# A gated delta-rule layer: the base inverse of each chunk turned by a transposing DMA, with new orders of all queues

## The chip, the cores and the metric

The kernel runs on one core of a Trainium2 chip. What is measured is the device time of one execution in microseconds, as the median of three runs. Next to it stands one execution taken by the hardware profiler, from which all rows in this text come. TensorE (PE) multiplies matrices into PSUM banks, VectorE (DVE), ScalarE (ACT) and GpSimd (POOL) work elementwise, SyncE (SP) only issues DMAs. Each engine takes its instructions in the order in which they are written, and waits at an instruction until its semaphores are reached.

## What is computed

A layer with a feed-forward part, a gated delta-rule attention and the feed-forward part again, on x of 8 x 512 x 256. The attention has 16 heads of width 128; queries, keys and values go through a causal convolution of four taps and a SiLU.

```python
def step(St, inp):
    q_, k_, v_, a_, b_ = inp
    sk = jnp.einsum('bhij,bhj->bhi', St, k_)
    err = sk - v_
    Sn = a_[..., None, None] * St - b_[..., None, None] * err[..., None] * k_[..., None, :]
    o_ = jnp.einsum('bhij,bhj->bhi', Sn, q_)
    return (Sn, o_)
...
o = (o - mu) * jax.lax.rsqrt(var + 1e-05) * ln_w + ln_b
g = jax.nn.sigmoid(x @ Wg).reshape(B, S, NH, D)
o = (o * g).reshape(B, S, NH * D)
return o @ Wo
```

and around it

```python
x = x + 0.5 * _L0_ffn_ref(_layernorm(x, axis=-1), ...)
x = x + _L0_attn_ref(_layernorm(x, axis=-1), ...)
x = x + 0.5 * _L0_ffn_ref(_layernorm(x, axis=-1), ...)
```

## The kernel before

The recurrence is computed in chunks of 128 positions. Four heads (`U`) go together, so there are 4 groups of heads x 8 batch rows = 32 sequences (`SEQ`), each of 4 chunks (`NC`), 128 chunks or steps (`STEPS`) in all. A first phase holds the first feed-forward part and the preparation of the weights; the steps of the attention begin while it runs out. The last feed-forward part begins while the last steps run.

For a chunk t the work is this. `project` makes three tiles of keys, queries or values and one of the gate; ScalarE (`acc`) and VectorE (`tap`) convolve them, ScalarE applies the SiLU. `key_high`, `key_low`, `query_high` and `query_low` split keys and queries into two f16 halves. `gram_k` and `gram_q` multiply keys with keys and queries. The scan `decays` (L1812, VectorE) makes the decays of the chunk from `diag`, which GpSimd writes in `strengths` (L1303). `system` (L1821) and `mixing` multiply the two products by the decays. GpSimd takes the identity off (`system16`, L1318) and masks the result to blocks of two by two (`first_inverse`, L1330): this is the base inverse, held transposed in `tt16`. `t16` is the same matrix not transposed. In before, TensorE turns it with four matmuls against the identity (L3686) and ScalarE copies it from the bank to SBUF (L2816).

Six levels then double the blocks until the inverse is whole: `level_a` (L3699) and `level_b` (L3711, L3713) on TensorE, a mask on VectorE (L1842), a copy on ScalarE (L2833, the last one L2827). Level 0 needs `t16` and `tt16`. Then `first_solution`, `check_solution`, `residual` (L1852), `correction`, `corrected` (L1859) solve; `read` (L3808, L3809) makes the output, `w_decayed`, `w_high`, `w_low` (L1377) and `update` (L3791 to L3793) the new state with the keys turned by a DMA (`turn_k`). The output is normed (`statistics`, `root`, `normed`), turned (`out_turned`), shifted (`affine`, L2867), multiplied by the gate (`gated`, L1415), split into halves (`high`, `low`, L1422) and multiplied by the output weights (`output`, L3845). A first chunk has no `scaled_k`, `scaled_q`, `state_k`; a last chunk has no `w_low` and `update`.

Matrices of the inverse (`am16`, `tt16`, `t16`) and the banks of the levels are there twice, by t % 2. `diag`, `decay`, `prod`, `k16`, `q16` are there once.

The order of the work is written out by hand for the first nine and the last fourteen steps; between them stands `for s in range(9, STEPS - 14): step(s)` on each engine, and `step(s)` lists what the engine does in that step, for chunks s - 4 to s + 3. Nothing else sets the order. GpSimd's step before is

```python
system16(s - 1)
first_inverse(s - 1)
w_low(s - 3)
scaled_k(s - 2)
low(s - 4)
root(s - 3)
system_low(s - 1)
scaled_q(s - 2)
key_low(s)
gated(s - 3)
strengths(s + 1)
query_low(s)
```

Here `tt16` of chunk t is free for `first_inverse` once `correction` of t - 2 is done. SyncE holds the only queue of the DMAs: in each step a key transpose, a load of the cumulative decays, a load of the decay rows for the next scan, and in some steps weights.

## Time and profile before

| | us |
|---|---|
| median of three runs (lowest, highest) | 2295.71 (2295.01, 2296.26) |
| the profiled execution | 2296.41 |
| its span, first to last instruction | 2294.7 |
| TensorE busy | 2217.0 |
| VectorE busy | 2035.9 |
| ScalarE busy | 2036.0 |
| GpSimd busy | 2006.2 |

The profiled execution is 0.7 us above the median, 1.7 us of it lie outside the span. Busy time is the time in which at least one instruction of the engine runs. A matmul's record is longer than the spacing to the next one, so the busy time of TensorE counts the tails too. The granted clock of TensorE was 0.996 of full speed on the mean. The chain of waits, followed back from the last instruction, has TensorE for 70% of the span, ScalarE for 10, GpSimd for 9, VectorE for 5, and 5 in which nothing that the profile shows was waited for.

### The profile page before, as it was taken

The page shows a single profiled execution, that of the slowest core. Times are in us where ns is not written, and L with a number is a line of the kernel's source. Part 1 is how long each engine was busy: PE and PEld are TensorE (multiplying, and loading weights), DVE is VectorE, ACT ScalarE, POOL GpSimd, SP SyncE. Part 2 cuts the span into 40 slices and gives each one's busy share as a digit, 9 for nine tenths or more (in the row PEclk, how much of TensorE's full clock was granted, in tenths as well). Part 3 has the DMA queues.
Part 4 walks back from the last instruction along what each step waited for, and adds up shares of the span by engine and source line. Part 5 has one row for each costly group of instructions (what it writes and reads, how often), then busy time and mean ns, then how long its engine had stood idle before and what let it go on. Part 6 is the DMA issues. An engine that isn't in the chain of part 4 may idle for free.

```text
span 2294.7 us, 67026 instructions
## 1 busy us (share of the span) xinstructions
PE 2217.0 (97%) x25520; PEld 1665.0 (73%) x25520; DVE 2035.9 (89%) x4475; ACT 2036.0 (89%) x4212; POOL 2006.2 (87%) x2095
## 2 busy tenths in 40 slices
PE   4999999999999999999999999999999999999999
PEld 2555677777777777777777777777777777777765
DVE  8888999999999999999999999999999999998644
ACT  3876899999999999999999999999999999899765
POOL 4875789999999999999999999999999999988875
PEclk8999999999999999999999999999999999999999
DMA  5352112222231222112322122212322232212101
GB/s 139 123 155 71 41 44 43 48 48 48 57 70 44 57 48 48 42 40 48 84 48 50 45 48 48 48 42 59 66 57 48 48 64 43 48 43 43 22 29 47
DMA packets 174238, 128.94 MB, mean 56 GB/s; under 512 B 122848, under 2 KB 135136, under 8 KB 173792
## 3 DMA queue, kind: packets, MB, share of 16 engines
q1 hardware_dynamic: 173920, 124.66, 24.0%
q8 instruction: 205, 3.36, 0.6%
q14 instruction: 113, 0.93, 0.1%
HBM read 85.69 MB, written 13.77 MB: 43 GB/s over the span
## 4 chain that ended last, share of the span: by engine, by line
PE 70%; ACT 10%; POOL 9%; DVE 5%; issue 5%; DMA 0%; SPq 0%; POOLq 0%; ACTq 0%; DVEq 0%
PE bank L3878 19%; PE bank L3845 5%; PE bank L3738 4%; PE bank L3809 4%; PE bank L3808 4%; PE bank L3947 3%; PE bank L3699 3%; PE bank L3713 3%; POOL k_narrow L1415 3%; PE bank L3711 2%; PE bank L831 2%; PE bank L3822 2%; PE bank L3985 2%; ACT k_wide L2833 2%; PE bank L3728 2%
## 5 line engine op out<-in xcount | busy, mean ns | idle before, releaser
L1915 DVE SCALAR_TENSOR_TENSOR k_rows<-bank,k_prm,k_rows 128x511 f32<-128x511 f32 (+2 forms) x1152 | 850.8, 740 | 9.8 <-ACT k_rows L2715 3.9
L3878 PE MATMUL bank<-k_z,k_kqv 128*128 128x512 f16 x2304 | 635.4, 380 | 5.5 <-DVE k_rows L1915 4.3
L2833 ACT ACTIVATE k_wide<-bank 128x512 f16<-128x512 f32 x640 | 386.1, 604 | 76.8 <-PE bank L3713 76.2
L1842 DVE TENSOR_TENSOR k_y<-bank,k_masks 128x256 f16<-128x256 f32 x768 | 317.9, 415 | 14.5 <-PE bank L3699 13.5
L1415 POOL TENSOR_TENSOR k_narrow<-k_narrow,k_rows 128x512 f32<-128x512 f32 x128 | 247.3, 1932 | 86.1 <-ACT k_narrow L2867 85.8
L2715 ACT ACTIVATE k_rows<-bank,k_prm 128x512 f32<-128x512 f32 x384 | 299.9, 781 | 18.6 <-PE bank L3878 18.1
L3713 PE MATMUL bank<-k_wide,k_y 128*128 128x64 f16 x3072 | 271.2, 193 | 0.2
L3713 PEld LDWEIGHTS bank<-k_wide,k_y 128*128 128x128 f16 x3072 | 206.6, 98 | 42.1 <-DVE k_y L1842 1.7
L3711 PE MATMUL bank<-k_y,k_wide 128*128 128x64 f16 x2560 | 236.1, 193 | 0.9 <-DVE k_y L1842 0.7
L3699 PEld LDWEIGHTS bank<-k_wide 128*128 128x128 f16 x3072 | 167.5, 98 | 93.5 <-ACT k_wide L2833 77.0
L3878 PEld LDWEIGHTS bank<-k_z,k_kqv 128*128 128x128 f16 x2304 | 175.7, 98 | 80.8 <-issue 7.1
L2725 ACT ACTIVATE k_rows<-k_rows 128x512 f32<-128x512 f32 x384 | 229.2, 629 | 0.4 <-DVE k_rows L1915 0.4
L3699 PE MATMUL bank<-k_wide 128*128 128x64 f16 x3072 | 215.1, 193 | 4.8 <-ACT k_wide L2833 1.7
L3711 PEld LDWEIGHTS bank<-k_y,k_wide 128*128 128x128 f16 x2560 | 190.8, 98 | 26.5 <-DVE k_y L1842 8.7
L3878 PE MATMUL bank<-k_z,k_gate 128*128 128x512 f16 x768 | 207.3, 378 | 0.0
L2857 ACT ACTIVATE k_narrow<-bank,a_shift,a_rstd 128x128 f32<-128x128 f32 x512 | 192.6, 466 | 2.2 <-POOL a_shift L1388 1.5
L3845 PE MATMUL bank<-k_wo,k_solve 128*128 128x256 f16 x1536 | 188.4, 272 | 0.8 <-DVE k_narrow L1871 0.7
L3809 PE MATMUL bank<-k_solve,k_wide 128*128 128x128 f32 x1024 | 182.7, 275 | 0.1
L1318 POOL TENSOR_TENSOR k_wide<-k_solve,k_ident 128x512 f16<-128x512 f32 x128 | 163.3, 1275 | 9.4 <-DVE k_solve L1821 8.8
L1812 DVE TENSOR_TENSOR_SCAN a_prod<-a_decay,k_diag 128x516 f32<-128x516 f32 x128 | 159.9, 1250 | 0.4 <-issue 0.2
L1396 POOL TENSOR_TENSOR a_k<-k_rows,a_k 128x512 f16<-128x512 f32 x128 | 149.7, 1170 | 10.9 <-ACT a_k L2761 10.9
L1330 POOL TENSOR_TENSOR k_wide<-k_wide,k_mask0t 128x512 f16<-128x512 f16 x128 | 149.2, 1166 | 9.8 <-PE bank L3782 0.4
(176 smaller groups left out, 6790.1 us busy)
## 6 DMA issues: line engine op xcount, KB each, us to landing
a_decay<-decay_rows SPq DMA_DIRECT2D x128, 258.0 KB, 3.7
k_solve<-cumulative_rows SPq DMA_DIRECT2D x96, 258.0 KB, 3.7
weight_pairs<-k_wide SPq DMA_DIRECT2D x15, 512.0 KB, 2.9
k_kqv<-weight_pairs SPq DMA_DIRECT2D x9, 512.0 KB, 3.9
stream<-in_L_attn_x SPq DMA_DIRECT2D x8, 512.0 KB, 7.5
out<-stream SPq DMA_DIRECT2D x7, 512.0 KB, 2.9
k_rows<-in_L_attn_Wk SPq DMA_DIRECT2D x4, 512.0 KB, 4.7
k_rows<-in_L_attn_Wq SPq DMA_DIRECT2D x4, 512.0 KB, 4.7
```

The source lines that it names most:

```text
L1415: nc.gpsimd.tensor_tensor(oa[:, :, :], oa[:, :, :], gb[:, n % 2, :, c * C:(c + 1) * C], ALU.mult).then_inc(m["pool_og"], 1)
L1842: nc.vector.tensor_tensor(even(y16[:, j], mb), bank[LEV[par]][:, 0:U * C // 2].rearrange("p (u b m) -> p u b m", u=U, m=mb), masks[:, j].r ...
L1915: nc.vector.scalar_tensor_tensor(out=dst[:, d:S], in0=bank[PJ[j % 2]][:, 0:S - d], scalar=prm[:, i, U * (n // B) + u, TAPS - 1 - d:TAPS - ...
L2715: nc.scalar.activation((kb, qb, vb)[i][:, n % 2, u], bank[PJ[j % 2]][:, :], ACT.Identity, bias=prm[:, i, h, TAPS:], scale=prm[:, i, h, TAP ...
L2725: nc.scalar.activation(dst, dst, ACT.Silu).then_inc(m[f"act_silu{j}"], 1)
L2833: nc.scalar.activation(both, bank[LEV[par]][:, :].rearrange("p (two b m) -> p two b m", two=2, m=mb), ACT.Copy).then_inc(m[f"act_lev{par}" ...
L3699: mm = pe.matmul(at_half(LEV[par], 0, u), am16[:, par, u], halves(t16[par][:, u], mb, 0), start=True, stop=True)
L3711: pe.matmul(at_half(LEV[par], 0, u), tt16[par][:, u], halves(y16[:, j, u], mb, 0), start=True, stop=True)
L3713: mm = pe.matmul(at_half(LEV[par], half, u), y16[:, j, u], halves(tt16[par][:, u], mb, 1), start=True, stop=True)
L3809: mm = pe.matmul(units(OUT)[:, u], mix[:, t % 2, u], wv[:, u], start=not c, stop=True)
L3845: mm = pe.matmul(bank[SUM][:, 0:H], o[:, u], wo16[:, wh, u], start=(u == 0 and wh == 0 and o is oh), stop=(u == U - 1 and wh == 1))
L3878: mm = pe.matmul(bank[PJ[j % 2]][:, :], wt, z16[:, zh, k, cols], start=(x == 0), stop=(x == 5))
```

## The change

`first_inverse` of TensorE and of ScalarE are gone, with their two semaphores. In their place SyncE issues a transposing DMA from `tt16` to `t16` for each chunk, `turn_base`, once GpSimd has written `tt16` and the last `level_a` of the chunk two before has read `t16`. `level_a(t, 0)` waits for it. The orders of all engines, in `step` and where they are written out, are new.

```diff
-        dma="decay cum pairs kt",
-        pe="gram0 gram1 l0 y0 y1 t0 t1 vt kz w0 aw corr ot o upd wo pj0 pj1 pj2 pj3",
+        dma="decay cum pairs kt base0 base1",
+        pe="gram0 gram1 y0 y1 t0 t1 vt kz w0 aw corr ot o upd wo pj0 pj1 pj2 pj3",
...
+        def turn_base(t):
+
+            if not known(t):
+                return
+            par = t % 2
+            sp.wait_ge(m["pool_tt"], t + 1)
+            need(sp, m[f"pe_y{par}"], NL * (t // 2))
+            sp.dma_start(t16[par], tt16[par].rearrange("p u c -> p (u c)"), transpose=True)\
+                .then_inc(m[f"dma_base{par}"], 16)
...
         def step(s):
             turn_k(s + 2)
             load_cum(s + 1)
+            turn_base(s + 2)
             load_decay(s + 3)
...
         def step(s):
+            gated(s - 4)
             system16(s - 1)
+            query_low(s - 1)
             first_inverse(s - 1)
+            scaled_k(s - 2)
             w_low(s - 3)
-            scaled_k(s - 2)
             low(s - 4)
             root(s - 3)
+            strengths(s)
+            key_low(s)
+            scaled_q(s - 2)
             system_low(s - 1)
-            scaled_q(s - 2)
-            key_low(s)
-            gated(s - 3)
-            strengths(s + 1)
-            query_low(s)
...
         def step(s):
+            decays(s - 1)
+            tap(s + 1, 2, 3)
+            system(s - 1)
             residual(s - 3)
             level(s - 2, 2)
-            system(s - 1)
             corrected(s - 3)
...
             output(s - 4)
-            tap(s + 2, 2, 3)
             level(s - 1, 1)
-            decays(s)
...
-        def first_inverse(t):
-            if not known(t):
-                return
-            act.wait_ge(m["pe_l0"], t + 1)
-            nc.scalar.activation(t16[t % 2], units(LEV[t % 2]), ACT.Copy).then_inc(m["act_t0"], 1)
...
         def step(s):
-            affine(s - 3)
-            first_solution(s - 2)
-            silu(s + 2, 1)
+            query_high(s)
             level(s - 1, 1)
-            query_high(s)
+            silu(s + 2, 2)
             gate(s + 2)
+            high(s - 3)
             acc(s + 3, 0)
             level(s - 1, 2)
             w_decayed(s - 2)
             w_high(s - 2)
-            high(s - 3)
             acc(s + 3, 1)
-            one(s + 2)
             level(s - 1, 3)
             silu(s + 3, 0)
-            silu(s + 2, 2)
             key_high(s + 1)
-            first_inverse(s)
+            row_ends(s)
+            one(s + 2)
+            state_ends(s - 1)
             acc(s + 3, 2)
             level(s - 1, 4)
             normed(s - 2)
             level(s, 0)
-            state_ends(s - 1)
             right_side(s - 1)
             level(s - 1, 5)
-            row_ends(s)
+            affine(s - 2)
+            silu(s + 3, 1)
+            first_solution(s - 1)
...
-            need(pe, m[f"act_lev{par}"], NL * (t // 2))
-            for u in range(U):
-                mm = pe.matmul(units(LEV[par])[:, u], tt16[par][:, u], ident16[:, :], start=True, stop=True)
-            mm.then_inc(m["pe_l0"], 1)
...
             if j == 0:
-                pe.wait_ge(m["act_t0"], t + 1)
+                pe.wait_ge(m[f"dma_base{par}"], 16 * (t // 2 + 1))
+                need(pe, m[f"act_lev{par}"], NL * (t // 2))
...
         def step(s):
-            level_b(s - 1, 0)
+            state_k(s - 2)
+            out_turned(s - 3)
+            level_b(s - 2, 5)
+            level_a(s - 1, 1)
             project(s + 2, 3, 0)
             project(s + 2, 3, 1)
-            level_b(s - 2, 5)
-            out_turned(s - 3)
-            level_a(s - 1, 1)
+            level_b(s - 1, 1)
+            first_solution(s - 2)
+            gram_k(s)
             project(s + 2, 3, 2)
...
+            level_a(s - 1, 4)
             update(s - 2)
-            first_inverse(s)
-            level_a(s - 1, 4)
             project(s + 3, 2, 2)
```

The first place is GpSimd in a step of the loop. Before, from the low half of the system (L1340) on to w's low half (L1377):

```order
L1340 TENSOR_TENSOR k_wide<-k_solve,k_wide 128x512
L1368 TENSOR_TENSOR k_narrow<-k_rows,k_solve 128x512
L1396 TENSOR_TENSOR a_k<-k_rows,a_k 128x512
L1415 TENSOR_TENSOR k_narrow<-k_narrow,k_rows 128x512
L1303 TENSOR_TENSOR k_diag<-k_ident,k_bcol 128x4x128
L1405 TENSOR_TENSOR a_q<-k_rows,a_q 128x512
L1318 TENSOR_TENSOR k_wide<-k_solve,k_ident 128x512
L1330 TENSOR_TENSOR k_wide<-k_wide,k_mask0t 128x512
L1377 TENSOR_TENSOR k_wide<-k_wide 128x512
```

After, the same engine from the scaled queries (L1402, before L1368) on; L1374 was L1340, L1449 the gating multiply L1415, L1352 was L1318, L1439 was L1405, L1364 the mask L1330, L1388 the scaled keys, L1411 was L1377:

```order
L1402 TENSOR_TENSOR k_narrow<-k_rows,k_solve 128x512
L1374 TENSOR_TENSOR k_wide<-k_solve,k_wide 128x512
L1449 TENSOR_TENSOR k_narrow<-k_narrow,k_rows 128x512
L1352 TENSOR_TENSOR k_wide<-k_solve,k_ident 128x512
L1439 TENSOR_TENSOR a_q<-k_rows,a_q 128x512
L1364 TENSOR_TENSOR k_wide<-k_wide,k_mask0t 128x512
L1388 TENSOR_TENSOR k_narrow<-k_rows,k_solve 128x512
L1411 TENSOR_TENSOR k_wide<-k_wide 128x512
```

The gating multiply stood behind the key's low half and ahead of the strengths; now it stands between the low half of the system and the first multiply of the next system. The query's low half has come between that one and the mask, and the scaled keys ahead of w's low half.

The second place is VectorE around the scan, with the mask of level 1 (L1842) ahead of it. Before:

```order
L1842 TENSOR_TENSOR k_y<-bank,k_masks 128x64x4
L1812 SCALAR_TENSOR_TENSOR a_prod<-a_decay,k_diag 128x516
L1852 TENSOR_TENSOR k_solve<-bank,k_solve 128x512
L1842 TENSOR_TENSOR k_y<-bank,k_masks 128x32x8
L1821 TENSOR_TENSOR k_solve<-bank,a_prod 128x512
L1859 TENSOR_TENSOR k_solve<-k_solve,bank 128x512
L1915 SCALAR_TENSOR_TENSOR k_rows<-bank,k_prm,k_rows 128x511
```

After; L1876 was L1842, L1846 the scan L1812, L1949 a tap (L1915), L1855 the system L1821, L1886 the residual L1852, L1893 was L1859:

```order
L1876 TENSOR_TENSOR k_y<-bank,k_masks 128x64x4
L1846 SCALAR_TENSOR_TENSOR a_prod<-a_decay,k_diag 128x516
L1949 SCALAR_TENSOR_TENSOR k_rows<-bank,k_prm,k_rows 128x509
L1855 TENSOR_TENSOR k_solve<-bank,a_prod 128x512
L1886 TENSOR_TENSOR k_solve<-bank,k_solve 128x512
L1876 TENSOR_TENSOR k_y<-bank,k_masks 128x32x8
L1893 TENSOR_TENSOR k_solve<-k_solve,bank 128x512
```

Behind the scan stood the residual; now a tap and the system stand there.

The third place is TensorE between the state update and the values' transposes. Before, the last matmul of the update, the base and `level_a(s - 1, 4)` stood ahead of a projection:

```order
L3793 MATMUL bank<-k_wide,a_kt 128x128
L3686 MATMUL bank<-k_ident,k_wide 128x128 x4
L3699 MATMUL bank<-k_wide 128x64 x4
L3878 MATMUL bank<-k_z,k_kqv 128x512 x2
L3728 MATMUL bank<-k_ident,k_rows 128x128 x4
L3738 MATMUL bank<-k_narrow 128x128 x4
```

After; L3777 was L3793, L3862 was L3878, L3712 was L3728, L3695 and L3697 were L3711 and L3713:

```order
L3777 MATMUL bank<-k_wide,a_kt 128x128
L3862 MATMUL bank<-k_z,k_kqv 128x512 x2
L3712 MATMUL bank<-k_ident,k_rows 128x128 x4
L3695 MATMUL bank<-k_y,k_wide 128x64
L3697 MATMUL bank<-k_wide,k_y 128x64
```

The base is gone, and level a 4 stands ahead of the update.

## Rows read from the trace of the kernel before

**Rows 1.** The page's first part: busy us, share of the span, instructions.

```profile
PE 2217.0 (97%) x25520; PEld 1665.0 (73%) x25520; DVE 2035.9 (89%) x4475; ACT 2036.0 (89%) x4212; POOL 2006.2 (87%) x2095
```

**Rows 2.** Timeline: the scan, a system multiply, a tap, and five gating multiplies (start us, us).

```profile
1003.66 1.22 DVE L1812 TENSOR_TENSOR_SCAN a_prod<-a_decay,k_diag 128x516 f32<-128x516 f32 x1
...
1003.84 2.10 POOL L1415 TENSOR_TENSOR k_narrow<-k_narrow,k_rows 128x512 f32<-128x512 f32 x1 [0.50 <-ACT k_narrow L2867]
...
1006.52 0.69 DVE L1821 TENSOR_TENSOR k_solve<-bank,a_prod 128x512 f32<-128x512 f32 x1 [0.20 <-PE bank L3639]
...
1007.73 0.74 DVE L1915 SCALAR_TENSOR_TENSOR k_rows<-bank,k_prm,k_rows 128x511 f32<-128x511 f32 x1
...
1019.43 2.10 POOL L1415 TENSOR_TENSOR k_narrow<-k_narrow,k_rows 128x512 f32<-128x512 f32 x1 [0.47 <-ACT k_narrow L2867]
...
1033.28 2.04 POOL L1415 TENSOR_TENSOR k_narrow<-k_narrow,k_rows 128x512 f32<-128x512 f32 x1 [1.66 <-ACT k_narrow L2867]
...
1048.68 1.83 POOL L1415 TENSOR_TENSOR k_narrow<-k_narrow,k_rows 128x512 f32<-128x512 f32 x1 [0.35 <-ACT k_narrow L2867]
...
1064.05 2.11 POOL L1415 TENSOR_TENSOR k_narrow<-k_narrow,k_rows 128x512 f32<-128x512 f32 x1 [0.51 <-ACT k_narrow L2867]
```

**Rows 3.** Windows, one cycle: busy of PE, PEld, DVE, ACT, POOL (instructions), clock, DMA.

```profile
1003.84:1064.07 60.23, 59.40 (x742) 46.24 (x741) 55.68 (x126) 56.73 (x121) 55.88 (x58) 1.00 0.20 46
```

**Rows 4.** The chain of waits through TensorE: start us, us, engine, tile, line, count.

```profile
1008.35 0.22 PE bank L3808 x2
...
1011.04 0.86 PE bank L3878 x4
...
1012.63 0.22 PE bank L3686 x4
...
1013.41 0.44 PE bank L3728 x4
...
1015.30 0.12 PE bank L3699 x4
1015.42 1.31 PE bank L3845 x12
```

**Rows 5.** The chain of waits where it leaves TensorE, some 15 us later.

```profile
1028.15 0.49 ACT k_wide L2816
...
1033.28 2.02 POOL k_narrow L1415
...
1039.87 1.17 POOL k_wide L1377
...
1041.17 0.22 PE bank L3791
```

**Rows 6.** Timeline of GpSimd: gating multiply alone, system, mask, a key's low half.

```profile
265.24 1.28 POOL L1415 TENSOR_TENSOR k_narrow<-k_narrow,k_rows 128x512 f32<-128x512 f32 x1
...
1008.01 1.28 POOL L1318 TENSOR_TENSOR k_wide<-k_solve,k_ident 128x512 f16<-128x512 f32 x1
1009.37 1.16 POOL L1330 TENSOR_TENSOR k_wide<-k_wide,k_mask0t 128x512 f16<-128x512 f16 x1
...
1017.80 1.16 POOL L1396 TENSOR_TENSOR a_k<-k_rows,a_k 128x512 f16<-128x512 f32 x1
```

**Rows 7.** Timeline near the start, where the gating multiply begins before the scan.

```profile
309.42 1.27 POOL L1415 TENSOR_TENSOR k_narrow<-k_narrow,k_rows 128x512 f32<-128x512 f32 x1
309.86 1.92 DVE L1812 TENSOR_TENSOR_SCAN a_prod<-a_decay,k_diag 128x516 f32<-128x516 f32 x1
```

**Rows 8.** DMA issues: tiles, queue, kind, count, KB, median us to landing.

```profile
a_kt<-a_k SPq DMA_TRANSPOSE x96, 3.1
k_gate<-weight_pairs SPq DMA_DIRECT2D x3, 512.0 KB, 6.1
```

**Rows 9.** Waits from 400 to 2000 us: waiter, releaser, us, times, longest.

```profile
DVE k_solve L1852 <- PE bank L3772: 43.2, 104, 0.5
...
DVE k_solve L1821 <- PE bank L3639: 20.1, 102, 0.2
```

2411 lines of the change are left out of this document (1184 added, 1227 removed).

## The prediction

> **What bounds the kernel now.** I read the busy shares first. All four engines stand between 87 and 97% of the span [rows 1], so the view that decides is not who is busy but who waits. A sequence is four chunks, and the main loop repeats itself every four steps: the gating multiply of GpSimd starts at 1003.84, 1019.43, 1033.28, 1048.68 and 1064.05 [rows 2], that is 15.59, 13.85, 15.40 and 15.37 us, together 60.2 us a cycle. In that cycle TensorE shows 59.40 us busy, VectorE 55.68, ScalarE 56.73, GpSimd 55.88 [rows 3].
>
> TensorE's busy time holds the tails of its matmuls. What it really needs I take from its spacing where the chain of waits runs through it [rows 4]: four matmuls of 512 columns 0.86 us, twelve of 256 1.31, four of 128 0.22, four of 64 0.12, two records of an f32 product (they make one product of 128 columns) 0.22, four f32 transposes 0.44. A full step has 24 of 512 columns (5.16), 68 of 64 (2.04), 56 of 128 in f16 (3.08), 12 f32 products (2.64), 8 transposes (0.88) and the output (1.31): 15.11 us. Over four steps, without the 12 matmuls of one state update (0.66) and 8 f32 products (1.76) that a first or last chunk has not, 58.0 us. So TensorE loses 2.2 us of 60.2.
>
> Where it loses them the chain shows: it leaves TensorE at about 1026, goes through ScalarE, where the copy of the base inverse has 0.49 us of it, through the affine, the gating multiply (2.02) and four GpSimd operations, and is back on TensorE at 1041.17 [rows 5]. For 15.2 of 60.2 us ScalarE and GpSimd set the pace, for 45 us TensorE does.
>
> The gating multiply is slow because of the scan: the scan starts at 1003.66, the multiply at 1003.84, and it takes 2.10 us; without a scan beside it 1.28 [rows 2, 6]. Over the four it loses 0.82, 0.82, 0.76 and 0.55, 2.95 us a cycle. It goes the other way round too: where the multiply began first (309.42), the scan behind it took 1.92 us for 1.22 [rows 2, 7]. The Trainium skill ("SBUF — State Buffer", Who interferes with whom) says so as a rule: a VectorE operation with two SBUF inputs and a GpSimd operation that reads SBUF don't share, the later one stands still. By that rule, the trace agrees (2.10 and 1.92).
>
> **The base on TensorE.** Gone are four matmuls of 128 columns a step, 0.22 us [rows 4], 0.88 a cycle. On the chain lie those of three steps of four, 0.66 us; the fourth falls into the stretch that ScalarE and GpSimd set.
>
> **The base on ScalarE.** One activation a step goes, 0.49 us of its queue [rows 5]. Once a cycle it lies on the chain: 0.49. In the other steps ScalarE stands behind TensorE and its loss changes nothing there.
>
> **The transposing DMA.** Nothing of before shows one of 128 KB. That of the keys, 256 KB, lands 3.1 us after its issue, the slowest landing of a neighbour (the gate's weights) 6.1 us [rows 8]. I take 3.1, since form and queue are the same and the size is half. SyncE issues it behind the key transpose and the cumulative load of the same step, both due some microseconds earlier, and before the decay load, which the next scan needs a step later. Does it fit? Before, the masking multiply ends at 1010.53 [rows 6] and level 0 of the same chunk starts at 1015.30 [rows 4]. In the new order I count from the end of level b 5. The two levels, 0.12 + 0.33 us, bring the scan to +0.65; its 1.22, a tap 0.66 and the system multiply 0.6 (0.74 and 0.69 less the overlap of neighbours, [rows 2]) bring the first GpSimd multiply to +3.2; that one, the query's low half and the mask (1.35 + 1.12 + 1.13 by their spacing, [rows 6]) end at +6.8. TensorE has 11.7 us of work from that same point to level a 0. So the window is 4.9 us, of which 3.1 + 0.2 are used: 1.6 us spare, cost 0. With a 6.1 us landing it would be 1.4 us late in every step. The Trainium skill ("DMA: Bandwidth & Descriptors", Latency and other measured facts) gives 261 GB/s for a DMA transpose with a broken middle dimension; an estimate from that page is 0.5 us for these 128 KB against 1.0 for the keys. The sum would be the same by it.
>
> **GpSimd's order.** The multiply of the gate now stands right before the system multiply, which has to wait for the scan anyway; strengths moved behind the root, the scaled keys ahead of w's low half, the query's low half ahead of the mask. Does the scan stop costing? Between two gating multiplies lie 13.0 us of other work in a full step (1005.94 to 1018.96) [rows 2, 6]. Before, a full step was 13.0 + 2.10 + a wait of about 0.5. Now the end of the affine comes at +1.3 on the count above, the scan ends at +1.9, and the multiply runs to +2.9, before the system's result at +3.2: its stall costs nothing. But GpSimd can't begin its next round before the scan, tap and system are through. If it comes back-to-back, one operation is held for the scan: 13.0 + 1.2 + 1.15 = 15.35 us, against 15.59, 15.40 and 15.37. So GpSimd gains about 0.1 us a step at best where it is full; a step without scaled keys, scaled queries and low w has three operations of 1.15 less (3.4), and there GpSimd could do 12.0 but must follow TensorE. Floors of a cycle: GpSimd 3 x 15.35 + 12.0 = 58.0, TensorE 58.0 - 0.88 = 57.1. Moved but worth nothing on the chain: the affine-to-update path. It was 7.75 us (1033.28 to 1041.03, [rows 5]), and is +1.3 to +9.1, 7.8. The key operation sits in it in place of the strengths.
>
> **VectorE's order.** The scan now has a tap and the system behind it, not the residual, so the idle before the residual (43 us in 104 steps) and before the system (20 us) [rows 9] is filled. VectorE is not the bound (55.7 of 60.2), so I count 0 for it; it keeps the room for the scan's own stalls.
>
> **The sum.** 0.66 + 0.49 = 1.15 us a cycle, so 59.1, within the floors of 58.0. There are 32 sequences; the ragged ends, where the orders are written out, I count as one, so 31 x 1.15 = 36 us. First part and last feed-forward are touched only at their seams: 0. The profiled execution took 2296.4 us (span 2294.7), 0.7 above the median of the runs; 2296.4 - 36 = 2260, and I put the forecast at **2261 us**.
>
> **Rivals.**
> 1. All slack comes back: GpSimd and TensorE both run at their floor of 58.0 us. 2.2 x 31 = 69 us less, about 2227. For it: two engines lose work and the third fills its idle. Against it: steps differ by 2 us in what they need of each engine, and buffers are only one or two deep.
> 2. Only part arrives: the copy's 0.49 is eaten by the activation that moved into its place (the +1 of the gate stands now ahead of level 4), or the key operation makes w's low half late. 14 us less, 2282.
> 3. Scan and GpSimd still meet, now on the other side. GpSimd comes back-to-back, so the scan finds an operation under way and is held up to 0.7 us as at 309.86 [rows 7]; three full steps then take 13.0 + 2.5 = 15.5 us as before and the fourth keeps its 13.85. No change, 2296. For it: the scan now has no idle GpSimd ahead of it by any wait. The rule of the Trainium skill cited above ("SBUF — State Buffer", Who interferes with whom) would bring this about: whoever begins first keeps the other out for the whole instruction.
> 4. **Slower:** the base is late. If the transposing DMA lands 6.1 us after its issue, or SyncE is held by a load ahead of it by as much, level a 0 stands 1.4 us in each step at the head of TensorE's queue, and everything behind it too. TensorE has given back only 0.3 of that: 1.4 - 0.3 = 1.1 us in 124 steps, about 2430. It begins to cost from a landing of 4.7 us, and the kernel is slower than before from about 5.0.
> 5. That the change doesn't do what it says: the scan isn't apart in the code itself, since no semaphore keeps them so. That is rival 3.
>
> **How the numbers follow.** The forecast (2250 to 2274) has 0.47; rival 1 0.14; rival 2 0.14; rival 3 0.10; rival 4 0.15. The range 2226 to 2298 leaves out rival 4 and half of rival 1's lower side, about 0.2. About 0.2%, 4.6 us, is what a measurement of this kernel can tell from no change. Faster: forecast and rivals 1 and 2, 0.75; same: rival 3, 0.10; slower 0.15.
>
> **What would show it.** ScalarE has 128 activations less and TensorE 512 matmuls less. The DMA view has 128 more transposes, landing in about 3 us or less; no long wait for them stands before level a 0. The gating multiply's mean is still above 1.3 us but its idle before has shrunk; the scan's mean is above 1.25 us if rival 3 is at work. A cycle is 59.1 us. The chain of waits holds the copy no more and more of TensorE than 70%. I am wrong if GpSimd's full steps are longer than 15.6 us, or if level a 0 waits for a DMA.

## The result, and the profile after

The changed kernel takes 2302.48 us (median; 2299.85 to 2304.36 in eleven runs), the kernel before in runs of the same chips 2296.37 (2295.01 to 2298.03). The ratio is 1.0026, with a 95% interval of 1.0018 to 1.0035: slower by some 6 us, where the forecast said 35 less. The profiled execution has a span of 2300.8 us, before 2294.7.

The work that was to go is gone: 512 matmuls and 128 activations less than in [rows 1]. From the page's first part, and from its last, the transposes:

```profile
PE 2205.1 (96%) x25008; PEld 1650.6 (72%) x25008; DVE 2078.8 (90%) x4475; ACT 1998.2 (87%) x4084; POOL 1987.5 (86%) x2095
```

```profile
k_wide<-k_wide SPq DMA_TRANSPOSE x128, 2.4
a_kt<-a_k SPq DMA_TRANSPOSE x96, 3.1
```

TensorE has 11.9 us less to do, ScalarE 37.8 and GpSimd 18.7; VectorE has 42.9 more. One cycle, the answer to [rows 3], again from one gating multiply (now L1449) to the fourth after it:

```profile
1006.01:1066.23 60.22, 59.10 (x729) 45.91 (x726) 57.28 (x126) 55.66 (x117) 55.48 (x58) 1.00 0.23 56
```

It is 60.22 us long, and was 60.23. So in the steady part nothing at all has come of the change. To see where the 6 us are I cut each kernel's span at the starts of three gating multiplies, those of chunks 8, 104 and 127 (chunk 8 to chunk 104 are 24 cycles). All experiments stand in the table too; the last column but one is the median of the 24 cycles, the last one what irregular cycles add to 24 times that.

| kernel | to chunk 8 | 8 to 104 | 104 to 127 | to the end | cycle | irregular |
|---|---|---|---|---|---|---|
| before | 386.3 | 1445.4 | 350.5 | 112.5 | 60.21 | 0.4 |
| after | 388.0 | 1445.5 | 356.0 | 111.3 | 60.22 | 0.2 |
| base_dma_old_orders | 400.3 | 1454.9 | 353.5 | 112.5 | 60.25 | 8.9 |
| base_pe_new_orders | 402.9 | 1452.7 | 360.4 | 111.3 | 60.53 | 0.0 |
| short_low | 387.3 | 1433.4 | 354.2 | 111.4 | 59.69 | 0.8 |
| tap_first_wait | 389.4 | 1449.4 | 353.9 | 111.3 | 60.34 | 1.2 |
| after_short_tap | 390.9 | 1446.0 | 354.5 | 111.3 | 60.24 | 0.2 |
| before_short_tap | 384.1 | 1442.1 | 350.0 | 112.5 | 60.07 | 0.4 |
| before_short_low | 384.9 | 1445.5 | 349.6 | 112.5 | 60.22 | 0.2 |
| after_short_output | 388.6 | 1437.0 | 353.1 | 110.8 | 59.84 | 0.8 |
| mixed_base | 384.7 | 1460.3 | 352.7 | 112.6 | 60.25 | 14.3 |
| mixed_base_cover | 387.1 | 1463.8 | 354.2 | 112.5 | 60.17 | 19.8 |
| after_light | 384.9 | 1430.4 | 352.5 | 111.3 | 59.60 | 0.0 |
| before_light | 383.0 | 1427.0 | 346.3 | 112.5 | 59.46 | 0.0 |
| mixed_base_light | 383.1 | 1438.8 | 347.2 | 112.5 | 59.39 | 13.5 |
| after_light_output | 382.5 | 1401.2 | 345.4 | 110.7 | 58.38 | 0.1 |
| after_old_tail | 388.1 | 1445.9 | 354.5 | 112.5 | 60.24 | 0.1 |
| after_before_ends | 386.7 | 1445.4 | 351.7 | 112.6 | 60.23 | 0.0 |

The first column is 388.0, 388.1 and 386.7 in three kernels with the same code there (after, after_old_tail, after_before_ends), so after's 1.7 in it is little more than that. The other two numbers of after, 0.1 more in the 24 cycles and 1.2 less at the very end, leave the column between. The 5.5 us between chunk 104 and chunk 127 are where after loses its time.

**The scan.** In place of [rows 2], the timeline of after shows the scan (L1846) behind the low half of the system (L1374) on GpSimd, twice:

```profile
1004.61 1.15 POOL L1374 TENSOR_TENSOR k_wide<-k_solve,k_wide 128x512 f16<-128x512 f32 x1
1005.34 1.52 DVE L1846 TENSOR_TENSOR_SCAN a_prod<-a_decay,k_diag 128x516 f32<-128x516 f32 x1
1006.01 1.92 POOL L1449 TENSOR_TENSOR k_narrow<-k_narrow,k_rows 128x512 f32<-128x512 f32 x1 [0.24 <-ACT k_narrow L2895]
...
1049.49 1.17 POOL L1374 TENSOR_TENSOR k_wide<-k_solve,k_wide 128x512 f16<-128x512 f32 x1
1049.60 2.14 DVE L1846 TENSOR_TENSOR_SCAN a_prod<-a_decay,k_diag 128x516 f32<-128x516 f32 x1
1050.61 2.20 POOL L1449 TENSOR_TENSOR k_narrow<-k_narrow,k_rows 128x512 f32<-128x512 f32 x1
```

The scan starts at 1049.60 while L1374 runs until 1050.66, and ends at 1051.74, 1.08 us later; the gating multiply, begun at 1050.61, ends 1.07 us behind the scan. Each finishes within about 0.2 us of its own length (1.22 and 1.28) after the one before it, as by the rule of the Trainium skill ("SBUF — State Buffer", Who interferes with whom) that the prediction cited. The groups of instructions give the means, in ns, of before's scan and after's:

```profile
L1812 DVE TENSOR_TENSOR_SCAN a_prod<-a_decay,k_diag 128x516 f32<-128x516 f32 x128 | 159.9, 1250 | 0.4 <-issue 0.2
```

```profile
L1846 DVE TENSOR_TENSOR_SCAN a_prod<-a_decay,k_diag 128x516 f32<-128x516 f32 x128 | 200.3, 1565 | 0.1
```

**The chain of waits.** In [rows 4] and [rows 5] it ran on TensorE and then through ScalarE and GpSimd. In after VectorE has 13% of it (5 before), ScalarE 3 (10), GpSimd 1 (9). Here it leaves TensorE at the read and comes back to it at the output (L3829):

```profile
1012.76 0.24 PE bank L3793 x2
1013.02 0.31 DVE a_bn L1918 x2
...
1013.43 0.48 DVE a_bn L1918 x2
...
1014.48 0.37 DVE a_mv L1926 x4
...
1015.34 0.41 DVE k_y L1876
1015.75 1.04 DVE k_narrow L1905 x4
1016.79 0.14 issue
1016.93 1.47 PE bank L3829 x12
```

The output has to wait for the new state (L1905) because both use one bank. The waits of TensorE, chunk 8 to 104 or nearly so (400 to 1850 us): first before, then after.

```profile
PE bank L3791 <- POOL k_wide L1377: 12.7, 24, 0.6
```

```profile
PE bank L3862 <- DVE k_rows L1949: 8.5, 24, 0.4
PE bank L3829 <- DVE k_narrow L1905: 8.3, 48, 0.2
PE bank L3806 <- ACT k_narrow L2885: 6.9, 23, 0.3
```

Before, this view lists 0.53 us a cycle (12.7 / 24), for the low half of w. After, it lists 0.99 (23.7 / 24), in three other places, and 0.70 of it for results of VectorE. A wait for the base's DMA isn't among them. The view isn't complete: it lists no idle time of TensorE as short as 0.10 us, and where the tail of a matmul's record covers a wait it shows only the rest. That matters below.

### The profile page after: what moved, and what is told of

Its sections match the earlier page's. It is cut to its first block, busy times and chain, and to the rows that moved or that the text cites. A ratio compares the mean times of both kernels' runs of the same rounds, so it can differ in the third digit from the quotient of the medians.

```text
span 2300.8 us, 66128 instructions
## 1 busy us (share of the span) xinstructions
PE 2205.1 (96%) x25008; PEld 1650.6 (72%) x25008; DVE 2078.8 (90%) x4475; ACT 1998.2 (87%) x4084; POOL 1987.5 (86%) x2095
## 4 chain that ended last, share of the span: by engine, by line
PE 61%; DVE 13%; issue 4%; ACT 3%; POOL 1%; DMA 1%; SPq 0%; DVEq 0%; POOLq 0%; ACTq 0%
PE bank L3862 19%; PE bank L3829 6%; PE bank L3793 5%; PE bank L3792 4%; PE bank L3722 4%; PE bank L3930 3%; DVE a_bn L1918 3%; DVE a_prod L1846 3%; PE bank L3683 3%; DVE k_narrow L1905 3%; PE bank L3697 3%; PE bank L3806 2%; PE bank L3695 2%; ACT k_narrow L2885 2%; PE bank L3968 2%
## 5 line engine op out<-in xcount | busy, mean ns | idle before, releaser
L1949 DVE SCALAR_TENSOR_TENSOR k_rows<-bank,k_prm,k_rows 128x509 f32<-128x509 f32 (+2 forms) x1152 | 840.7, 739 | 12.0 <-ACT k_rows L2749 5.9
L3862 PE MATMUL bank<-k_z,k_kqv 128*128 128x512 f16 x2304 | 612.9, 379 | 14.3 <-DVE k_rows L1949 13.8
L1876 DVE TENSOR_TENSOR k_y<-bank,k_masks 128x256 f16<-128x256 f32 x768 | 319.6, 418 | 37.3 <-PE bank L3683 30.5
L1449 POOL TENSOR_TENSOR k_narrow<-k_narrow,k_rows 128x512 f32<-128x512 f32 x128 | 237.6, 1856 | 40.2 <-ACT k_narrow L2895 35.9
L3697 PE MATMUL bank<-k_wide,k_y 128*128 128x64 f16 x3072 | 270.9, 193 | 0.8 <-DVE k_y L1876 0.8
L3862 PEld LDWEIGHTS bank<-k_z,k_kqv 128*128 128x128 f16 x2304 | 185.3, 98 | 118.8 <-DVE k_rows L1949 17.2
L2759 ACT ACTIVATE k_rows<-k_rows 128x512 f32<-128x512 f32 x384 | 241.0, 631 | 9.5 <-DVE k_rows L1949 9.5
L3695 PE MATMUL bank<-k_y,k_wide 128*128 128x64 f16 x2560 | 236.6, 193 | 4.2 <-DVE k_y L1876 1.5
L3695 PEld LDWEIGHTS bank<-k_y,k_wide 128*128 128x128 f16 x2560 | 191.0, 98 | 55.3 <-DVE k_y L1876 27.0
L3697 PEld LDWEIGHTS bank<-k_wide,k_y 128*128 128x128 f16 x3072 | 206.6, 98 | 29.2 <-DVE k_y L1876 2.3
L3683 PE MATMUL bank<-k_wide 128*128 128x64 f16 x3072 | 214.0, 193 | 11.5 <-ACT k_wide L2861 10.2
L3862 PE MATMUL bank<-k_z,k_gate 128*128 128x512 f16 x768 | 208.9, 380 | 0.8 <-DVE k_rows L1949 0.7
L1846 DVE TENSOR_TENSOR_SCAN a_prod<-a_decay,k_diag 128x516 f32<-128x516 f32 x128 | 200.3, 1565 | 0.1
L1352 POOL TENSOR_TENSOR k_wide<-k_solve,k_ident 128x512 f16<-128x512 f32 x128 | 162.9, 1273 | 41.8 <-DVE k_solve L1855 41.2
L3829 PE MATMUL bank<-k_wo,k_solve 128*128 128x256 f16 x1536 | 188.3, 272 | 11.1 <-DVE k_narrow L1905 10.0
L3793 PE MATMUL bank<-k_solve,k_wide 128*128 128x128 f32 x1024 | 184.9, 277 | 0.0
L3829 PEld LDWEIGHTS bank<-k_wo,k_solve 128*128 128x128 f16 x1536 | 141.4, 97 | 34.7 <-issue 16.0
```

The lines of the kernel that those rows point to most:

```text
L1846: nc.vector.tensor_tensor_scan(prod[:, :], decay[:, :], diag[:, :, :].rearrange("p u x -> p (u x)"), 0.0, ALU.mult, ALU.add).then_inc(m["d ...
L1876: nc.vector.tensor_tensor(even(y16[:, j], mb), bank[LEV[par]][:, 0:U * C // 2].rearrange("p (u b m) -> p u b m", u=U, m=mb), masks[:, j].r ...
L1949: nc.vector.scalar_tensor_tensor(out=dst[:, d:S], in0=bank[PJ[j % 2]][:, 0:S - d], scalar=prm[:, i, U * (n // B) + u, TAPS - 1 - d:TAPS - ...
L2759: nc.scalar.activation(dst, dst, ACT.Silu).then_inc(m[f"act_silu{j}"], 1)
L3683: mm = pe.matmul(at_half(LEV[par], 0, u), am16[:, par, u], halves(t16[par][:, u], mb, 0), start=True, stop=True)
L3695: pe.matmul(at_half(LEV[par], 0, u), tt16[par][:, u], halves(y16[:, j, u], mb, 0), start=True, stop=True)
```

## Experiments

**One part at a time.** First before's orders with the base by DMA alone (the DMA issued ahead of the next decay load), and after's orders with the base by TensorE and ScalarE. Both kernels have all steps written out one by one; what is shown is where the call stands in a step of the loop.

```diff
         def step(s):
             turn_k(s + 2)
             load_cum(s + 1)
+            turn_base(s + 2)
             load_decay(s + 3)
             load_pairs(s)
```

```diff
         def step(s):
...
             update(s - 2)
+            first_inverse(s)
             project(s + 3, 2, 2)
```

> The kernel before with its old orders; only the base inverse is turned by the DMA. Theory 'the DMA is harmless and the new orders eat its gain': a cycle of four steps, 60.23 us before, loses the three matmul groups (0.66) and the copy (0.49) that lay on its chain, so 59.1, and the time is about 2260. Theory 'the DMA itself costs': level a 0 waits for the transpose, a cycle of 60.2 or more, 2296 to 2302.

> The changed kernel's new orders with the base turned by TensorE and ScalarE again. Theory 'the new orders cost': a cycle longer than after's 60.22 by 0.7 to 1.4 us, 2325 to 2345. Theory 'the DMA itself costs': shorter than after's, 2290 or less. If the bound is VectorE alone, neither the matmuls nor the copy shows: 60.2 to 60.4, about 2303 to 2308.

base_dma_old_orders: 2321.65 us, ratio 1.0109 (1.0094 to 1.0124). base_pe_new_orders: 2326.73, ratio 1.0134 (1.0119 to 1.0149). Neither half is any good alone. In the old orders a cycle stays at 60.25 us though TensorE and ScalarE lost the base; in the new orders putting it back costs 0.3 us a cycle, 7 of the 24 us, and the rest at the start and the end, where I placed it. So in the loop the new orders cost 0.32 us a cycle (60.53 against 60.21 with the base on TensorE), and the DMA is worth 0.31 in them: the two cancel. Neither run fell where its theories put it. base_dma_old_orders is above both, by its start and three cycles. base_pe_new_orders is within 2325 to 2345 only by the start and the end, as its cycle is 0.31 us above after's and not 0.7 to 1.4.

Three cycles of base_dma_old_orders are 2 to 4 us too long. The wait that does it is that of a projection for the gate's weights (6.4 us, three times); their load stood behind the base's DMA on SyncE, which waited for GpSimd's mask.

**The scan's stalls.** short_low makes the low half of the system for one of four heads from chunk 2 on; tap_first_wait exchanges scan and tap and lets the gating multiply wait for the scan.

```diff
-            nc.gpsimd.tensor_tensor(al16[:, par], at[:, :, :], am16[:, par],
+            n = U if t < 2 else 1
+            nc.gpsimd.tensor_tensor(al16[:, par, 0:n], at[:, 0:n, :], am16[:, par, 0:n],
```

```diff
             pool.wait_ge(m["act_oa"], t + 1)
+            if 5 <= t < STEPS - 18:
+                pool.wait_ge(m["dve_scan"], t + 4)
...
-            decays(s - 1)
             tap(s + 1, 2, 3)
+            decays(s - 1)
             system(s - 1)
```

> The changed kernel, but GpSimd's operation that stands under way when the scan comes (low half of the system) is done for one head of four only, three are left out. Theory 'the lock': the scan finds GpSimd idle and takes 1.22 us instead of 1.56 on the mean, VectorE's busy time in a cycle falls from 57.3 to 55.8, the cycle by 1.2 to 1.5 us to about 58.9, 2262. Theory 'the order of VectorE's queue': the scan gets short, but the cycle stays at 60.0 to 60.2 and the time at 2296 to 2302.

> The changed kernel, the tap behind the scan put ahead of it and the gating multiply made to wait for the scan's end, so that the scan starts 0.7 us later and finds GpSimd's operation over. Nothing is left out. Theory 'the lock': scan 1.22 to 1.3 us, the projection no longer waits for the held tap, cycle 59.0 to 59.6, 2265 to 2283. Theory 'the order': 60.0 or more, since the new state still stands behind mixing and level 4; 2296 or more.

short_low: 2285.87 us, ratio 0.9957 (0.9943 to 0.9971), cycle 59.69, mean of the scan 1290 ns instead of 1565. tap_first_wait: 2306.7, ratio 1.0045 (1.003 to 1.006), cycle 60.34; the gating multiply now always takes 1.28 us in the 24 cycles, but GpSimd spends what it saves in waiting for the scan, and the scan still takes 1432 ns, since another operation of GpSimd is under way when it starts. short_low lies between its two theories (58.9 and 60.0 or more), tap_first_wait where the second put it. So keeping the two apart by a wait is worth nothing, and at most 0.5 us a cycle hangs on the scan being held and on the 0.8 us of GpSimd work together, not the 2.95 us that GpSimd's multiply lost in before.

**Which engine holds the cycle?** The same cut in before, and a cut of a VectorE tap in both.

```diff
+            e = S if t < 2 or (j, d) != (1, 3) else 128
             nc.vector.scalar_tensor_tensor(
-                out=dst[:, d:S], in0=bank[PJ[j % 2]][:, 0:S - d],
+                out=dst[:, d:e], in0=bank[PJ[j % 2]][:, 0:e - d],
```

> After, but from chunk 2 on the last tap of one of the three convolved tiles (j = 1, d = 3) is made for 125 of 509 columns only; the rest is left out. VectorE has some 0.5 us less in each step, an estimate from the tap's 0.74 us. Theory 1 (VectorE has come to set the pace in after: 57.3 of 60.2 us busy, against 55.7 before, with the output, the scan and a tap on the chain of waits): the cycle falls by 1 us or more, the time by 25 us or more, to below 2278. Theory 2 (GpSimd and the chain through it set the pace, VectorE still has room): a cycle falls by under 0.3 us, the time by under 9 us, 2294 to 2302.

> Before, with the same columns of the same tap left out, 0.5 us of VectorE a step. If VectorE is no bound there, as the prediction said (55.7 of 60.2 us, waits for TensorE ahead of the residual and the system), the time falls by under 9 us, to 2288 to 2296. If it sets the pace in both kernels, it falls by 25 us or more, as in after. The difference between the two tells what the new orders took from VectorE's room.

> Before, with the low half of the system made for one of four heads from chunk 2 on; the rest is left out. GpSimd has some 0.8 us less in each step. The same cut in after gave 16.6 us. If GpSimd set the pace in before's full steps (13.0 + 2.1 + 0.5 us), as the prediction had it, the cut is worth 0.5 us or more in three steps of four: 45 us or more, below 2252. If it stood on the chain only because everything there is about equally long, it is worth as little as in after, 10 to 20 us: 2276 to 2286.

after_short_tap: 2300.04 us, ratio 1.0021 (1.0011 to 1.003), which is 2.4 less than after; the intervals of the two ratios overlap, and the cycle is 60.24 against 60.22, so this is no clear gain. before_short_tap: 2291.78, 0.9983 (0.9974 to 0.9993). before_short_low: 2295.10, 0.9997 (0.9988 to 1.0006), no change. The theory that the length of VectorE's work had come to set the pace in after fell here: half a microsecond a step less of it brings nothing in the loop, in spite of 13% on the chain. Where its operations stand in the queue this doesn't test, as TensorE still waits for the same two results (8.7 and 8.6 us in place of 8.5 and 8.3). Nor does GpSimd set it in before, where 0.8 us a step less brings nothing, less even than the 10 to 20 us of my lower case: in before the cut operation stands ahead of the gating multiply, not between it and the update.

**TensorE's own pace.** after_light takes work from all three others at once, after_short_output from TensorE alone.

```diff
-            nc.gpsimd.tensor_tensor(k16[:, 1], kb[:, n % 2, :, c * C:(c + 1) * C], k16[:, 0],
+            h = U if t < 2 else 1
+            nc.gpsimd.tensor_tensor(k16[:, 1, 0:h], kb[:, n % 2, 0:h, c * C:(c + 1) * C], k16[:, 0, 0:h],
...
-            nc.scalar.activation(dst, dst, ACT.Silu).then_inc(m[f"act_silu{j}"], 1)
+            e = S if t < 2 or i == 0 else 128
+            nc.scalar.activation(dst[:, 0:e], dst[:, 0:e], ACT.Silu).then_inc(m[f"act_silu{j}"], 1)
```

```diff
-                for wh, o in ((0, oh), (0, ol), (1, oh)):
+                for wh, o in ((0, oh), (0, ol), (1, oh)) if t < 2 else ((0, oh), (1, oh)):
```

> After, with work taken from the three other engines at once, from chunk 2 on: GpSimd makes the low halves of the system, the keys and the queries for one of four heads (some 2.4 us a step less, an estimate), VectorE the last tap of each convolved tile for 125 of 509 columns (1.5 us less), ScalarE the SiLU of query and value tiles for 128 of 512 columns. TensorE's work is untouched. What is left is TensorE's own pace. Theory 1 (TensorE needs far more than the 57.1 us a cycle that the prediction added up; its busy time less its waits for other engines says 59.2): a cycle is 59.0 to 59.4 us, and the kernel 2262 to 2275. Theory 2 (the prediction's count of 57.1 is right and the other three engines are what holds the cycle at 60.2): a cycle is 57.1 to 58.3, the kernel below 2240.

> After, with 8 of the output's 12 matmuls from chunk 2 on (the product of the low half with the high weights is left out); the other engines do all their work. TensorE has 0.44 us less a step, 1.75 a cycle. Theory 1 (TensorE is all but full: 59.2 of 60.2): a cycle falls by 1 us or a little more and then the others hold it, the time is 2265 to 2280. Theory 2 (VectorE and GpSimd hold the cycle, TensorE has 3 us of room): it falls by less than 0.3 us a cycle, the time stays above 2293.

after_light: 2280.64 us, cycle 59.60, with two waits of TensorE listed, 0.66 us a cycle in sum, so 58.9 of its own at most. Both numbers are above theory 1 (59.0 to 59.4, 2262 to 2275) and further above theory 2, so other waits are left in this kernel and the cut didn't bare TensorE's own pace. after_short_output: 2290.9, ratio 0.9975 (0.9965 to 0.9984), cycle 59.84: 1.75 us a cycle less for TensorE give 0.4, the rest is waited away, 0.7 us a cycle at out_turned (0.3 in after) and 0.6 at a projection (0.35). That is between the two theories (1 us or more, under 0.3). TensorE doesn't decide alone.

**The base alone, with SyncE's queue in the other order.** mixed_base is before with the base of chunks 11 to 115 by DMA, issued behind the weights; mixed_base_cover moves one product.

```diff
             load_pairs(s)
             load_last(s)
+            if not output_weights(s):
+                turn_base(s + 2)
...
             v_turned(s - 1)
+            level_a(s, 0)
             state_k(s - 1)
             level_b(s - 1, 4)
-            level_a(s, 0)
```

> Before, with its own orders; chunks 11 to 115 (the loop) have their base from the transposing DMA, issued behind the decay and weight loads of a step, the ends from TensorE and ScalarE as before. base_dma_old_orders was as long a cycle as before (60.26) and lost its 25 us at the start (14), at three weight loads that stood behind the base's DMA (9) and at the end (3). Theory 1: with those three gone nothing is left, since the 0.22 us that TensorE no longer spends on the base come back as a wait of state_k for the new state: 2296, within 4 us of before. Theory 2: a DMA of 128 KB a step costs something by itself: 2300 or more. The prediction's sum would be 2265.

> The last kernel with one more exchange: level_a(s, 0) stands ahead of state_k(s - 1), so that the wait for the new state has 0.2 us more of TensorE's work ahead of it. Theory 1 (the base's matmuls were the cover of that wait, 0.3 us twice a cycle): the cycle falls by 0.4 to 0.6 us, the kernel is at 2283 to 2288 and beats both. Theory 2 (another loop of dependencies is as long): nothing changes, 2294 to 2298. Theory 3: the base's DMA now lands late for level a 0, in all steps: 2300 or more.

mixed_base: 2314.33 us, ratio 1.0076 (1.0061 to 1.0091); mixed_base_cover: 2318.87, 1.0095 (1.008 to 1.011). By the number both belong to the theory that the DMA costs something (2300 or more), but most of the time isn't lost in every step. The ordinary cycle is 60.25 and 60.17, and the 24 cycles of mixed_base have 14.3 us of excess in three of them. There the base, not the weights, comes late. The chain of waits and SyncE's timeline of mixed_base, at the second of the three (L1202 is the load of weights for one of keys, queries and values, L1176 the base's DMA; GpSimd's mask ended at 1132.76):

```profile
1135.55 0.55 SPq L1202
...
1136.19 4.91 DMA k_wide<-k_wide
```

```profile
1128.41 0.41 SPq L1145 DMA_DIRECT2D a_decay<-decay_rows  x1
1135.55 0.55 SPq L1202 DMA_DIRECT2D k_kqv<-weight_pairs  x1
1136.19 1.24 SPq L1176 DMA_TRANSPOSE k_wide<-k_wide  x1
```

The load waits 6.6 us for the last projection with the old weights, the base stands 3.4 us behind it, and then it lands 4.9 us after its issue, beside 512 KB of weights, not 2.4. TensorE waits 3.6 us for it, until 1141.15. In the windows view of mixed_base (clock in the last column but two) its granted clock is 1.00 before the wait and 0.50 behind it, 1.2 GHz in place of 2.4:

```profile
1130.00:1134.00 4.00, 4.00 (x47) 3.23 (x44) 3.96 (x12) 3.92 (x9) 3.92 (x5) 1.00 0.53 86
1143.00:1145.00 2.00, 2.00 (x17) 1.14 (x16) 1.44 (x4) 1.01 (x2) 0.00 (x0) 0.50 0.39 72
```

In the 24 cycles the clock stood at 0.50 for 10.2 us in all, beside the second and the third of the long waits, which loses 5.1 us of work. With the 9.3 us of the three waits (below) that is about the excess of 14.3. So the late base is the mechanism of rival 4, in three cycles of 24, and its price is half as much again as the wait. After puts the base ahead of the load and pays nothing there.

Why the other 21 cycles didn't get shorter shows at the new state. In before (update L3793, base L3686, new state L1871, values' transposes L3728, state_k L3738):

```profile
1012.42 0.22 PE L3793 MATMUL bank<-k_wide,a_kt 128*128 128x128 f16 x1
...
1012.47 0.39 PE L3686 MATMUL bank<-k_ident,k_wide 128*128 128x128 f16 x4
...
1012.67 1.12 DVE L1871 SCALAR_TENSOR_TENSOR k_narrow<-k_narrow,a_last,bank 128x128 f32<-128x128 f32 x4 [0.63 <-PE bank L3793]
...
1013.24 0.60 PE L3728 MATMUL bank<-k_ident,k_rows 128*128 128x128 f32 x4
1013.94 1.13 PE L3738 MATMUL bank<-k_narrow 128*128 128x128 f32 x8
```

and in mixed_base, without the base (update L3833, new state L1907, transposes L3768, state_k L3778):

```profile
1014.13 0.22 PE L3833 MATMUL bank<-k_wide,a_kt 128*128 128x128 f16 x1
...
1014.38 1.12 DVE L1907 SCALAR_TENSOR_TENSOR k_narrow<-k_narrow,a_last,bank 128x128 f32<-128x128 f32 x4 [0.64 <-PE bank L3833]
...
1014.73 0.60 PE L3768 MATMUL bank<-k_ident,k_rows 128*128 128x128 f32 x4
1015.65 1.13 PE L3778 MATMUL bank<-k_narrow 128*128 128x128 f32 x8 [0.32 <-DVE k_narrow L1907]
```

From the last matmul of the update to state_k it is 1.52 us in both (1012.42 to 1013.94, 1014.13 to 1015.65). And in both state_k starts 0.15 us after the new state ends (1013.79 and 1015.50), so in before too TensorE was waiting for it, though the waits view lists nothing there. The transposes begin 0.70 us ahead of state_k in before and 0.92 in mixed_base: the 0.22 us of the base have become waiting. It is so in two of the four steps of every cycle (in the other two the first chunk has no state_k, or the new state is the plain copy behind a first chunk, which ends earlier). The base was done while TensorE had to wait for the new state anyway. Over the 24 cycles:

```profile
PE bank L3778 <- DVE k_narrow L1907: 15.1, 47, 0.3
PE bank L3831 <- POOL k_wide L1413: 12.5, 24, 0.6
PE bank L3739 <- DMA k_wide<-k_wide: 9.3, 3, 3.6
```

The 15.1 us are 0.63 a cycle in 47 waits of 0.32; 0.10 of each was idle in before as well, unlisted, so 0.44 a cycle is new. In the step of a first chunk, where level b follows the transposes, the gap grows by 0.19 us more. Together that is 0.63 of the 0.66 that the sum had put down as gain. The second row is before's wait for w's low half, 12.7 there and 12.5 here: so the stretch through ScalarE and GpSimd comes back as late as ever, although ScalarE lost its copy. Its timeline in mixed_base, at the place where [rows 5] had the copy:

```profile
1030.77 0.60 ACT L2869 ACTIVATE k_wide<-bank 128x512 f16<-128x512 f32 x1 [0.20 <-PE bank L3753]
1031.26 1.50 ACT L2893 ACTIVATE k_narrow<-bank,a_shift,a_rstd 128x128 f32<-128x128 f32 x4
...
1034.00 0.78 ACT L2903 ACTIVATE k_narrow<-bank,k_lnb,k_lnwn 128x512 f32<-128x512 f32 x1
```

It waits for TensorE's level b there. From the first `silu` of the stretch to the affine (L2867 before, L2903 here) it is 5.87 us in before (1026.49 to 1032.36) and 5.80 in mixed_base (1028.20 to 1034.00). Of the 0.49 us, 0.07 are left.

mixed_base_cover halves the wait for the new state (7.3 us in place of 15.1), and the base's DMA comes late instead, as level a 0 now stands earlier:

```profile
PE bank L3739 <- DMA k_wide<-k_wide: 19.4, 26, 5.3
```

Three of these 26 waits are the long ones, 14.2 us; the other 23 have 5.2 us, 0.2 in nearly every cycle. The cycle falls by 0.08 us where I had forecast 0.4 to 0.6, and theory 3 holds in one step of a cycle.

**With room on the other engines.**

> Before, with the cuts of after_light, from chunk 2 on: the low halves of system, keys and queries on GpSimd for one of four heads, the last tap of each convolved tile on VectorE for 125 of 509 columns, the SiLU of query and value tiles on ScalarE for 128 of 512. The base is turned by TensorE and ScalarE. after_light has a cycle of 59.6 us. Theory 1 (what is left is TensorE's own work, 58.9 in after_light, so 59.8 with the base's 0.88, and no engine but it): a cycle of 59.9 to 60.2. Theory 2 (a chain of waits through several engines, in which the cuts hardly lie, holds the cycle): 60.2, as in before, and with it the next kernel too. Theory 3 (before was held by the other three engines): under 59.5.

> The last kernel with the base of chunks 11 to 115 by the transposing DMA, in the same orders, as in mixed_base, where the cycle stayed at 60.2. Here the other engines have room. Theory 1 (TensorE's own work sets the pace once they have room): the cycle is 0.6 to 0.9 us shorter than in before_light, which is the prediction's term for the base on TensorE. Theory 2 (a chain through several engines holds it): under 0.2 us shorter.

> after_light and after_short_output in one: less work on all four engines, TensorE's by 0.44 us a step (8 of 12 output matmuls). The cycle fell by 0.6 us with the first alone and by 0.4 with the second alone, of 60.2. Theory 1 (each held the other up): together they give 1.5 us or more, a cycle of 57.8 to 58.7. Theory 2 (a chain of waits through several engines, untouched by either, is as long): together no more than 1.1 us, a cycle of 59.1 or more.

before_light has the cuts of after_light in before, mixed_base_light the same in mixed_base; after_light_output is after_light with the shorter output. They take 2270.33, 2285.49 and 2241.8 us, with cycles of 59.46, 59.39 and 58.38. before_light is the plainest: its only row of TensorE's waits in 24 cycles is

```profile
PE bank L3796 <- POOL k_wide L1378: 0.6, 4, 0.2
```

and its cycle of 59.46 is below every value of theories 1 and 2 and within theory 3 (before was held by the other three engines, under 59.5). By the listed waits 59.4 us a cycle would be TensorE's own. They aren't: the wait for the new state is there too. Two timelines of TensorE, the first where nothing is waited for, and VectorE's new state (L1874) of the second:

```profile
1030.88 0.60 PE L3733 MATMUL bank<-k_ident,k_rows 128*128 128x128 f32 x4
1031.32 1.06 PE L3743 MATMUL bank<-k_narrow 128*128 128x128 f32 x8
...
1046.14 0.60 PE L3733 MATMUL bank<-k_ident,k_rows 128*128 128x128 f32 x4
1046.84 1.13 PE L3743 MATMUL bank<-k_narrow 128*128 128x128 f32 x8
```

```profile
1045.57 1.12 DVE L1874 SCALAR_TENSOR_TENSOR k_narrow<-k_narrow,a_last,bank 128x128 f32<-128x128 f32 x4 [0.57 <-PE bank L3798]
```

The transposes take 0.44 us up to state_k in the first and 0.70 in the second, where state_k starts 0.15 us after the new state ends (1046.69). This is so in 48 steps of the 24 cycles: 0.26 us twice a cycle. The first matmul of the update (L3796) comes 0.53 us behind the start of the one before it, in place of 0.22, in 23 of the 24 cycles; that is 0.30 us more, for w's low half. So of 59.46 us 0.8 are waiting, and TensorE's own need with the base is 58.6 us a cycle or less. The 0.75 us by which the cycle is under before are what the other engines' work took there. In mixed_base_light the base's matmuls are gone and the cycle is 0.07 shorter; the wait for the new state has 15.8 us. Theory 2 was right for this pair: even with room on the other engines the base is worth nothing in these orders, as it lies in a wait. after_light_output is 1.84 us a cycle below after; its two parts alone gave 0.62 and 0.38. That is theory 1: each held the other up. No engine's own work fills the cycle of 60.2. What holds it goes through TensorE and the others by turns, and beside each stretch stands another that is nearly as long.

**The end.**

> The orders of after up to the end of the loop on every engine; what is still to do from there on (the last fourteen steps and the last feed-forward) stands in the order of before. The base goes by DMA everywhere. In after the steady cycle is as long as before (60.22 against 60.23 us), and from the gating multiply of chunk 104 to that of chunk 127 it takes 356.0 us, before 350.5. Theory 1: those 5.5 us are the written-out tail's order alone. Then the time is 2297, 5.5 below after, and level with before. Theory 2: the tail is longer because of the base's DMA or because the body leaves the engines in another phase; then it stays at 2302 or more (a seam may cost 1 or 2 us of its own).

> After up to the end of its loop; from there on before's order, and the bases of the last twelve chunks (116 to 127) turned by TensorE and ScalarE again. after_old_tail, the same with the base by DMA, was no faster than after: in its last part level a 0 waits 6.3 us for the base's DMA (7 times), where after waits 3.9 us for level copies of ScalarE (6 times). Theory 1: the end of after is longer for two separate reasons, its own order and the DMA's landing, and only without both does it fall to before's: about 2297. Theory 2: the loop leaves the end in another phase, and the 5.5 us stay: 2302.

```diff
+LAST_BASE = 116
...
+            if not known(t) or by_dma(t):
+                return
...
+            act.wait_ge(m["pe_l0"], t - LAST_BASE + 1)
+            nc.scalar.activation(t16[t % 2], units(LEV[t % 2]), ACT.Copy).then_inc(m["act_t0"], 1)
```

Both have before's order behind the loop; the diff is the base of the second. after_old_tail: 2302.83 us, ratio 1.0028 (1.0016 to 1.0039), so theory 1, as it was put there, fell. after_before_ends: 2299.24, 1.0011 (1.0002 to 1.0021). Waits of TensorE from the gating multiply of chunk 108 on, in after and then in after_old_tail:

```profile
PE bank L3683 <- ACT k_wide L2861: 3.9, 6, 1.0
...
PE bank L3683 <- DMA k_wide<-k_wide: 1.0, 3, 0.5
```

```profile
PE bank L10721 <- DMA k_wide<-k_wide: 6.3, 7, 1.6
```

In the old order of the end the base's DMA is late for level a 0; the new order avoids most of that, but there level a waits for ScalarE's level copies. Without both, after_before_ends needs 351.7 us from chunk 104 to 127 (356.0 in after, 354.5 in after_old_tail, 350.5 before), and its total is 3 us below after. So of the 5.5 us 1.5 go with the end's order, 2.8 with the base's DMA there, and 1.2 stay; that they lie at the seam of the two orders isn't shown. after_old_tail's total gains nothing from its 1.5 us, as its last part is 1.2 longer again (112.5 against 111.3). None of the kernels with all of their work beats before.

## Why the prediction was wrong

The direction was wrong and the range of 2226 to 2298 didn't hold the time. The steps that failed are the sum's two gains, which were taken as lying on the one chain that decides, and two terms put at nothing: the new orders and the ends. By its steps:

- **The base on TensorE, 0.66 a cycle.** This failed first. 0.63 of it came back as waiting in mixed_base, 0.44 of that for the new state. The chain of waits had the four matmuls on it, with 0.10 us of "issue" ahead of state_k; in truth TensorE was already waiting there, as state_k started 0.15 us after the new state's end with the base and without it.
- **The copy on ScalarE, 0.49 a cycle.** Of it 0.07 arrived in mixed_base: the next level copy waits for TensorE.
- **What TensorE needs.** The sum gave 58.0 us and a loss of 2.2. before_light puts the need at 58.6 or less, so a loss of 1.6 or more: the size was off by 0.6 at most, and TensorE does lose time. The busy time of 59.40 [rows 3] holds tails that cover waits. This step doesn't make the forecast wrong: 58.6 without the base's 0.88 is still below 59.1.
- **The transposing DMA, 0.** Right for the loop, by 2.4 us of landing where I took 3.1. That is 0.7 us less for half the bytes; the estimate by the Trainium skill ("DMA: Bandwidth & Descriptors", Latency and other measured facts) was 0.5 for these bytes. At the end and beside a weight load it isn't free: 6.3 us in after_old_tail, 9.3 in mixed_base.
- **GpSimd's order.** Rival 3, given 0.10, has the stalls and the time of the loop. The gating multiply fell only from 1.93 to 1.86 us and the scan rose from 1.25 to 1.57. Its steps aren't rival 3's: the full ones are 15.44, 14.93 and 15.62 us, on the mean 15.33 for its 15.5, one of them over the 15.6 that was named as a sign of being wrong, and the short one 14.23 for 13.85. And the stalls are the smaller part of what was missed: with the scan nearly free and 0.8 us less GpSimd work the cycle is 59.69, with the multiply free and the scan at 1432 ns 60.34, and the forecast was 59.1. So that rival 3's time came out is in part luck.
- **The new orders, 0 for VectorE's and for TensorE's.** All of them together cost 0.32 us a cycle with the base on TensorE (base_pe_new_orders), which eats the 0.31 that the DMA is worth in them. That VectorE's length isn't the bound held: a shorter tap leaves after's cycle as it is and takes 0.14 off before's. But TensorE now has listed waits of 0.70 us a cycle for a tap and for the new state; in before there is no such wait for a tap, and an unlisted one for the new state. Which exchange costs what no run separates.
- **The sum, 36 us.** 0 in the loop. It took a gain on one chain for a gain of the cycle. TensorE has 61% of the chain of waits, where more than 70 was forecast. Rival 2's 14 us less isn't worked out either: without the copy's 0.49 the sum gives 0.66 x 31, 20 us less.
- **Ends and seams, 0.** Cost 5.5 us between chunk 104 and 127, 4.3 of them by the two causes above. It is this term that made the time longer than before.

What stays open: how the 0.5 us a cycle of short_low divide between the scan's stall and GpSimd's shorter work; which of the new orders cost the 0.32 us; and 1.2 us of the end.
